# Expert weights split into high and low halves two tiles ahead, at the end of a tile's turn

### What does this kernel compute?

```python
x = hidden_states.reshape(-1, 256)
probs = softmax(x @ gate_w.T)
topk_w, topk_idx = top_k(probs, 6)             # 64 experts, 6 for each token
topk_w = topk_w / sum(topk_w)
h = silu(einsum('th,eih->tei', x, experts_w1)) # 176 inner values
y = einsum('tei,ehi->teh', h, experts_w2)
routed_out = einsum('teh,te->th', y, combine)  # combine: the weights topk_w, spread over the experts
```

### What does the change do?

On ScalarE and on VectorE the split of tile 1's weights is made ahead of the loop. In turn i both engines split the weights of tile i + 2, as the last work of the turn; before, they split those of tile i + 1, on ScalarE as the first work of the turn and on VectorE between the hidden values' low half and the copy of the second product.

```diff
@@ ScalarE
             weights(0)
             rows_in(0)
             rows_in(1)
+            weights(1)
             for i in range(ETILES):
-                if i + 1 < ETILES:
-                    weights(i + 1)
                 if i + 2 < ETILES:
                     rows_in(i + 2)
                 act.wait_ge(S["hid_lo"], START["hid_lo"] + i - 1)
...
                 high(hid_hi[0:IHALF, i % 2, :], hid[0:IHALF, i % 2, :]).then_inc(S["hid_hi"], 1)
+                if i + 2 < ETILES:
+                    weights(i + 2)
@@ VectorE
             weights_low(0)
             rows_in(0)
             rows_in(1)
+            weights_low(1)
             for i in range(ETILES):
                 if i + 2 < ETILES:
                     rows_in(i + 2)
                 dve.wait_ge(S["hid_hi"], i + 1)
                 low(hid_lo[0:IHALF, i % 2, :], hid[0:IHALF, i % 2, :], hid_hi[0:IHALF, i % 2, :]).then_inc(S["hid_lo"], 1)
-                if i + 1 < ETILES:
-                    weights_low(i + 1)
                 if i:
                     row_done(i - 1)
+                if i + 2 < ETILES:
+                    weights_low(i + 2)
             row_done(ETILES - 1)
```

### What does the profiler show before the change?

The page is one execution under the profiler, slowest core; times in us unless marked ns, Lnnn a source line. Parts: engine busy times, 40 slices in busy tenths (PEclk is TensorE's granted clock), DMA queues, the critical chain, the costliest instruction groups (busy, mean ns, idle before and its releaser), DMA issues. The chain is left out here.

```text
span 2019.5 us, 33312 instructions
## 1 busy us (share of the span) xinstructions
PE 1563.9 (77%) x9484; PEld 1163.8 (58%) x9484; DVE 1336.6 (66%) x2124; ACT 921.8 (46%) x1696; POOL 670.9 (33%) x554
## 2 busy tenths in 40 slices
PE   6689996899978999779998874627777777777731
PEld 5466664666646666556665762426666666666620
DVE  3578886688866888668887461355555555555557
ACT  3455554655546555455554310115555555555510
POOL 0334443433334443243343027542222222222210
PEclk8799998999989999899999666769999999999975
DMA  3012210122201222002220023335666666665544
GB/s 132 0 55 62 62 57 13 39 63 69 63 16 31 62 62 63 31 18 63 68 62 29 0 91 139 134 132 186 186 183 188 186 186 189 179 192 164 162 146 162
DMA packets 111024, 198.12 MB, mean 98 GB/s; under 512 B 17481, under 2 KB 63063, under 8 KB 110816
## 3 DMA queue, kind: packets, MB, share of 16 engines
q1 hardware_dynamic: 98656, 171.75, 28.0%
q0 software_dynamic: 12288, 25.41, 3.5%
HBM read 160.96 MB, written 44.50 MB: 102 GB/s over the span
## 5 line engine op out<-in xcount | busy, mean ns | idle before, releaser
L972 DVE SCALAR_TENSOR_TENSOR e<-bank,scal,e 128x511 f32<-128x511 f32 (+2 forms) x384 | 287.3, 748 | 51.7 <-ACT e L763 16.4
L1315 POOL TENSOR_TENSOR ssq<-ssq,ysq 128x512 f32<-128x512 f32 x128 | 164.2, 1283 | 466.4 <-ACT ysq L768 466.4
L1361 POOL DMA_INDIRECT outputs<-hsw,x_rows x160 | 157.8, 986 | 442.3 <-DVE hsw L1260 416.8
L396 PE MATMUL bank<-hw_hi,ew_hi 128*88 128x128 f32 x640 | 159.7, 254 | 164.7 <-DVE ew_lo L884 164.7
L396 PE MATMUL bank<-h_hi,wi_hi 128*128 x512 | 240.0, 469 | 19.5 <-POOL wi_lo L1302 14.6
L471 PE MATMUL bank<-e,wn 128*128 128x512 f32 x512 | 252.8, 617 | 0.0
L884 DVE TENSOR_TENSOR hid_lo_rows<-hid_rows,hid_hi_rows 88x256 fp32r<-88x256 f32 x160 | 67.4, 421 | 253.6 <-ACT hid_hi_rows L714 205.1
L396 PEld LDWEIGHTS bank<-hw_hi,ew_hi 128*88 128x88 f32 x640 | 100.3, 157 | 202.9 <-DVE ew_lo L884 202.9
L398 PE MATMUL bank<-h_hi,wi_lo 128*128 x512 | 203.8, 398 | 0.0
L397 PE MATMUL bank<-h_lo,wi_hi 128*128 x512 | 203.5, 398 | 0.0
L763 ACT ACTIVATE e<-bank,scal 128x512 f32<-128x512 f32 x128 | 99.6, 778 | 202.1 <-PE bank L398 202.1
(11 more groups left out here) (244 smaller groups left out, 3688.9 us busy)
## 6 DMA issues: line engine op xcount, KB each, us to landing
ew<-expert_w SPq DMA_DIRECT2D x160, 432.0 KB, 3.3
wi<-in_w SPq DMA_DIRECT2D x128, 256.0 KB, 2.7
x_rows<-grouped SPq DMA_DIRECT2D x160, 130.0 KB, 3.2
wo<-out_w SPq DMA_DIRECT2D x128, 128.0 KB, 2.4
got<-outputs SPq DMA_DIRECT2D x16, 768.0 KB, 4.4
grouped<-zeros_out SPq DMA_DIRECT2D x65, 130.0 KB
outputs<-hsw,x_rows POOLq DMA_INDIRECT x160, 2.9
x_all<-x_t SPq DMA_DIRECT2D x4, 512.0 KB, 8.1
```

The costliest lines, as they stand in the source:

```text
L396: mm(out, w_hi, x_hi, start=first, stop=False)
L972: v.scalar_tensor_tensor(dst[:, d:], src[:, 0:SEQ - d], taps(TAPS - 1 - d), dst[:, d:], ALU.mult, ALU.add).then_inc(S[done], 1)
L1315: g_.tensor_tensor(ssq[:, :], ssq[:, :], ysq[:, :], ALU.add).then_inc(S["ssq_done"], 1)
L1361: g_.indirect_dma_start(outputs, bass.IndirectOffsetOnAxis(x_rows[:, i % XD, EMB:EMB + 1].bitcast(U32), 0), y_rows[:, i % YD, :], None, bo ...
```

### How long did it take before?

| | |
|---|---|
| time, median of 3 runs | 2022.85 us (2022.26 to 2023.18) |
| profiled execution, time | 2021.26 us |
| profiled execution, span | 2019.5 us |
| busy over the span: TensorE, VectorE, ScalarE, GpSimd | 77%, 66%, 46%, 33% |
| TensorE's granted clock, mean of the span | 0.913 |
| loads of expert weights | 160, 432 KB each, median 3.3 us from issue to landing |

### Faster or slower?

New time over old: 0.9007, so faster.

| | before | after |
|---|---|---|
| time, median | 2022.87 us | 1821.58 us (1820.64 to 1823.66, 4 runs) |
| ratio, 95% interval | | 0.9007 (0.8991 to 0.9022) |
| profiled execution's span | 2019.5 us | 1818.8 us |
| TensorE's granted clock, mean of the span | 0.913 | 0.903 |

What follows compares the result with a forecast made beforehand. It took TensorE's busy time, 2.59 us a turn, as the next limit: a gain of 160 x 1.03 = 165 us gives 1858 us; some 15 us off that gain for waits, transfers and end tiles makes 1872 us, between 1848 and 1916.

Steps and rivals of the forecast that it cites:

- this mechanism: Expert tiles: VectorE's split of the next tile's weights leaves the loop, ending TensorE's wait of 1.03 us a tile.
- TensorE's length of turn: Expert tiles: TensorE, busy 71.66 of 100 us, is the next limit, at 2.59 of the 3.62 us a turn.
- the deduction below: Some 15 us taken off the gain for small waits, the transfers and the first and last tiles; turn about 2.7 us.
- the 0.86 that was foreseen: Transfers' share in the expert tiles, rising from 0.62 to about 0.86 at 2.6 us a turn.
- The two rivals: Expert tiles: crowded transfers, 2.95 us a turn, 1916 us; or ScalarE's split waiting for its load, 2039 us (slower: 0.03).
- on both engines: ScalarE and VectorE: the weight split moves behind the hidden values' steps, into free time; VectorE waited 1.58 us a tile.
- a loop of four engines' steps: Expert-tile turn of 3.62 us: first product, SiLU 0.39, high half 0.43, then VectorE's low halves, 1.05 for the weights.

### Why the direction was right and the size wrong

**The cause.** The kernel went from 2022.87 to 1821.58 us because VectorE no longer makes the low half of the next tile's weights (1.05 us) between the hidden values' low half and the next first product. That step was one of a loop through TensorE, ScalarE and VectorE of 3.62 us a turn; without it TensorE runs from tile to tile without a wait, 2.37 us a turn. The prediction had this mechanism, and the runs bear it out: with the split still one tile ahead but placed before VectorE's wait for the hidden values' high half, the kernel took 1829.11 us; with the split one tile ahead and merely put behind the copy of the second product, 2117.95 us; with the split two tiles ahead but before that copy, 1822.11 us, so the copy's place brought nothing.

**The step that failed: TensorE's length of turn.** The prediction took TensorE's busy time, 71.66 of 100 us, for the least length of a turn, "2.59 of the 3.62 us", and so a gain of at most 165 us, 160 times the idle time of 1.03 us. The turn came out at 2.37 us with the same instructions. The missing 0.22 us is no work: it is the run-out of the last matmuls before the wait, the two transposes of the next rows, which the busy time counts in full. TensorE's timeline before the change (start, us, instruction; in brackets idle time and releaser):

```profile
1556.68 0.29 PE L396 MATMUL bank<-hw_hi,ew_hi 128*88 128x128 f32 x1 [1.01 <-DVE ew_lo L884]
...
1558.91 0.38 PE L653 MATMUL bank<-consts,x_rows 128*128 128x128 f32 x2
1560.30 0.29 PE L396 MATMUL bank<-hw_hi,ew_hi 128*88 128x128 f32 x1 [1.01 <-DVE ew_lo L884]
```

and after it:

```profile
1561.25 0.30 PE L396 MATMUL bank<-hw_hi,ew_hi 128*88 128x128 f32 x1
...
1563.49 0.38 PE L653 MATMUL bank<-consts,x_rows 128*128 128x128 f32 x2
1563.62 0.30 PE L396 MATMUL bank<-hw_hi,ew_hi 128*88 128x128 f32 x1
```

From the first product to the two transposes it is 2.23 us before and 2.24 us after. But before, the transposes run out for 0.38 us and only then does the idle time begin, while after, the next first product starts 0.13 us behind their start. The wait thus cost TensorE 1.01 us of idle time and some 0.25 us of an emptied pipe. Ends of matmuls are modelled, but the starts alone say the same: from the transposes to the next first product it is 1.39 us before and 0.13 us after, 1.26 us less, and 160 times that is 202 us. In the prediction's terms, 0.22 us over 160 turns are 35 us: 165 + 35 = 200 us, against 201 us measured. Of the 50 us between the 1872 us predicted and the 1822 us measured, this step is 35; the deduction below is the rest.

A page of the Trainium skill bears on this reading: "Perfetto Trace Analysis", section "Identifying the Most-Contended Engine", warns that the busy share of matmuls is no good measure of how near TensorE is to its limit, since matmuls are pipelined, and names the busy share of weight loads among those to use instead. The trace agrees on the first point: 71.66% busy would leave room for 1.40 times the pace, and the pace became 1.53 times what it was. On the second, the weight loads were busy 61.19 of 100 us before the change, 2.21 us a turn, and the turn came out at 2.37 us, between that and 2.59. The Trainium skill's page "TensorE: Matmul & The Clock Gate", section "Step-by-step: what each phase is for", says that in a stream the run-out of one matmul overlaps the filling of the next; here the next first product starts 0.13 us behind the start of transposes that take 0.38 us.

**The deduction that was not due.** The prediction took off 15 us for waits, crowded transfers and the ends. The transfers rose from 189 to 288 GB/s and their share from 0.62 to 0.90, close to the 0.86 that was foreseen, and in the 250 us from 1450 us on no matmul waited for them; one weight load of TensorE waited 0.3 us for rows. The two rivals, turns lengthened by crowded transfers and a weight split that waits for its load, did not come about at this pace: ScalarE's split waited 0.6 us for loads over all tiles. They may have been near: with one product that nothing reads taken out of each turn the kernel took 1798.10 us, 23.5 us less where 38 were in TensorE's work, and late loads of weights and rows appeared in the chain, though VectorE too was busy 93.50 of 100 us there.

**What was misread of the change.** The prediction had the split move behind the hidden values' steps "on both engines". On ScalarE it had always stood there: the end of one turn and the head of the next are the same place in a program, and its instructions are unchanged. It also spoke of a loop of four engines' steps; the loop runs through three engines, as SiLU and the high half are both ScalarE's. Neither touched the sum.

### What carries over to other kernels?

A step that could run at any time, placed behind a wait in an engine's program, joined here the loop that this wait belongs to: 2022.87 us with VectorE's weight split behind the wait, 1829.11 us with it ahead of the wait. Look in the chain of waits for such a step, and put it ahead of the wait or a tile further ahead. To size what opening a loop brings, do not take a waiting TensorE's busy time as the length of its turn: measure from start to start of its instructions where they follow closely, since busy time counts the run-out ahead of each wait as work (0.38 us where the next start needed 0.13). And compare the two programs' order engine by engine before costing a diff: here one half of it moved nothing.

### What did the runs show of the hardware?

- The clock: with 1.01 us of idle time in a turn of 3.62 us TensorE kept a granted clock of 1.00, while with the copy put into the loop, 1.34 us of idle time in a turn of 3.95, the granted clock of 50 us stretches fell as low as 0.57. At 1800 us the matmuls of the first product came every 0.15 us and not every 0.08, which is the lower of its two levels (1.2 against 2.4 GHz), and the turn took 4.89 us. Over all tiles the turn came to 4.21 us, so the clock cost some 41 us on top of the 53 us of the longer loop.
- The transfers of one core held 288 GB/s for 100 us, with a single wait of 0.3 us for a load on TensorE, and 306 GB/s, with a product less in each turn, with some loads late.
